# Attention and expert layer on eight cores: longer AV steps, numbers read in fours, loads and work lists in another order

## The diff under test

- A batch of `av` is eight key tiles, where it was four or eight (in the last phase 8, 4, 4 instead of 4, 4, 4, 4): 13 batches instead of 21.
- The ten transposes ahead of `dev:1` go, and `dev:1` stands ahead of `center` in PE's list.
- The load of key chunk 1 goes first, `xq` moves from ScalarE's queue to third place in SyncE's, and the rotary constants (`two` up to the mask) go ahead of chunks 2 to 4.
- The expert weights load in nine pieces as before, the first four ahead of all maxima. The other five, which followed the maxima of phases 0 to 4 one by one, now follow those of phase 4 (one), 5 (two) and 6 (two). They signal five semaphores instead of nine.
- Expert numbers are read into registers in aligned groups of four when the first of a group is needed.
- All four lists are in a new order, and some tasks change engine: the four evacuations `rows:0,2`, `rows:0,3`, `rows:1,0`, `rows:1,1`, the low part of chunk 2 and `aT:0` to VectorE; `x2l:0` to GpSimd; some `hT` to ScalarE; the 32 copies of expert weights are dealt out anew.

```diff
-SPIN = {("dev", 1): 10, ("K", 0): 2}
+SPIN = {("K", 0): 2}
...
-CUTS = {KEYS[0]: (4, 8), KEYS[1]: (4, 8, 16)}
-LAST_CUTS = (4, 8, 12, 16)
+CUTS = {KEYS[0]: (8,), KEYS[1]: (8, 16)}
+LAST_CUTS = (8, 12, 16)
...
-FIRST_LOADS = 4
+FOUR = 4
+LOADS = (4, 0, 0, 0, 0, 1, 2, 2, 0)
...
 PE_ORDER = """
-center@6 dev:1@0 K:0@6 dev:2@1 K:1@2 K:2@0 dev:3@1 V:1@6 rows:0,0@2 rows:0,1@1 rows:0,2@3 rows:0,3@4 dev:4@5 rows:1,0@4 rows:1,1@0 rows:1,2@1
+dev:1@6 center@0 K:0@6 K:1@0 dev:2@1 K:2@6 V:1@2 rows:0,0@1 rows:0,1@3 rows:0,2@0 rows:0,3@4 dev:3@5 dev:4@0 rows:1,0@4 rows:1,1@5 rows:1,2@1
...
 DVE_ORDER = """
-stats:0 var:1 rope:0 sum:0 var:2 rope:1 sum:1 rope:2 sum:2 max:0 var:3 max:1 max:2 max:3 max:4 max:5 whole:0,0 max:6 whole:0,1 var:4 whole:0,2 mt:0
+stats:0 var:1 rope:0 sum:0 rope:1 sum:1 var:2 rows:0,2 rows:0,3 rope:2 sum:2 rows:1,0 rows:1,1 lo:2 max:0 max:1 var:3 max:2 max:3 max:4 max:5 max:6
...
+        def expert_of(engine, kind, a, b, numbers):
+
+            first = b // FOUR * FOUR
+            if (a, first) not in numbers:
+                if kind not in weighted_kinds:
+                    weighted_kinds.add(kind)
+                    weights_in(kind, NLOAD // 2)
+                _, numbers[a, first] = nc.values_load_multi_w_load_instructions(
+                    number[0:1, a, first:first + FOUR], engines=[engine], min_val=0, max_val=NE - 1,
+                    skip_runtime_bounds_check_because="...")
+            return numbers[a, first][b - first]
...
+            load_turned(1)
             sp.dma_start(one[:, 0:O_WO], one_in[:, 0:O_WO]).then_inc(s["w_in"], 16)
-            load_turned(1)
+            sp.dma_start(xq[:], xq_in).then_inc(s["xq_in"], 16)
             load_turned(0)
-            load_turned(2)
             sp.dma_start(two[:, 0:T_MASK], two_in[:, 0:T_MASK]).then_inc(s["tab_in"], 16)
-            for n in range(3, NCH):
+            for n in range(2, NCH):
                 load_turned(n)
...
-            for k in range(FIRST_LOADS):
-                load_experts(k)
-            for f in range(len(PHASES)):
-                max_to_queries(f)
-                if FIRST_LOADS + f < NLOAD:
-                    load_experts(FIRST_LOADS + f)
+            for f, n in enumerate(LOADS):
+                if f:
+                    max_to_queries(f - 1)
+                for k in range(sum(LOADS[:f]), sum(LOADS[:f]) + n):
+                    load_experts(k)
...
-                for k in range(NLOAD):
-                    engine_of[kind].wait_ge(ew_in_s[k], 16)
...
-                taken(act, "rows", n - 2, NG - 1)
+                written(act, "rows", n - 2, NG - 1)
```

More of the change, by code:

```diff
@@ L135 @@
[L135 to L138, removed]
@@ L143 @@
[L143 to L146, removed]
@@ L147 @@
[L147 to L150, removed]
@@ L151 @@
-hT:1,1@4 wT:1@0 over:1@1 turned:1,0@2 gu:1,2@3 down:0,5@6 down:1,0@2 gu:1,3@1 turned:1,1@6 overw:1@0 gather:1,2@2 combine:0 hT:1,2@3 hT:1,3@0 part:5@1
-gu:1,4@6 down:1,1@2 down:1,2@3 gu:1,5@4 down:1,3@6 turned:1,2@2 combine:1 combine:2 hT:1,4@3 hT:1,5@0 combine:3 down:1,4@6 down:1,5@0 combine:4
-combine:5
+dev:1@6 center@0 K:0@6 K:1@0 dev:2@1 K:2@6 V:1@2 rows:0,0@1 rows:0,1@3 rows:0,2@0 rows:0,3@4 dev:3@5 dev:4@0 rows:1,0@4 rows:1,1@5 rows:1,2@1
+rows:1,3@6 max:0@4 max:1@5 max:2@3 rows:2,0@1 rows:2,1@4 rows:2,2@6 max:3@1 max:4@5 max:5@3 V:2@4 max:6@6 max:7@1 K:3@5 max:8@6 max:9@0 K:4@2 V:3@1
@@ new lines @@
+max:10@6 V:4@3 max:11@4 max:12@0 max:13@1 max:14@6 max:15@5 rows:2,3@4 scores:0@0 scores:1@3 scores:2@4 scores:3@1 scores:4@0 scores:5@6 rows:3,0@3
+scores:6@4 scores:7@5 max:16@1 max:17@0 rows:3,1@3 max:18@6 scores:8@1 max:19@4 scores:9@5 scores:10@0 max:20@3 max:21@6 scores:11@1 scores:12@2
+max:22@5 scores:13@4 max:23@0 scores:14@3 scores:15@1 av:0 max:24@6 max:25@2 rows:3,2@0 max:26@3 rows:3,3@4 max:27@6 max:28@5 max:29@0 out:0@1
+max:30@2 rows:4,0@3 av:1 scores:16@6 max:31@0 scores:17@3 max:32@4 scores:18@2 scores:19@1 max:33@6 max:34@5 scores:20@0 rows:4,1@3 scores:21@2
@@ new lines @@
+scores:22@4 scores:23@1 max:35@6 max:36@0 max:37@2 scores:24@5 scores:25@1 rows:4,2@4 max:38@6 scores:26@3 max:39@0 out:1@5 av:2 scores:27@6 max:40@1
+max:41@2 scores:28@3 max:42@4 scores:29@0 scores:30@6 scores:31@5 rows:4,3@1 out:2@3 max:43@0 max:44@6 max:45@2 av:3 max:46@0 scores:32@6 out:3@4
+scores:33@5 max:47@2 max:48@1 scores:34@3 scores:35@0 max:49@6 scores:36@2 aT:0@4 max:50@5 max:51@3 scores:37@1 y:0@4 scores:38@0 max:52@2 scores:39@6
+scores:40@4 scores:41@1 scores:42@5 max:53@0 av:4 scores:43@6 x2T:0@1 scores:44@2 scores:45@3 max:54@4 max:55@5 max:56@0 scores:46@6 max:57@1
@@ new lines @@
+scores:47@2 sgate:0@4 max:58@6 max:59@0 max:60@5 av:5 scores:48@6 scores:49@0 scores:50@1 max:61@2 scores:51@3 lg:0@5 max:62@6 max:63@4 scores:52@0
+scores:53@2 scores:54@1 max:64@5 scores:55@6 max:65@3 max:66@4 sup:0@0 scores:56@1 max:67@5 scores:57@6 scores:58@2 av:6 max:68@6 count:0@4 rank:0@0
+scores:59@1 out:4@5 max:69@2 scores:60@3 scores:61@6 max:70@4 scores:62@0 scores:63@1 max:71@5 max:72@3 scores:64@6 scores:65@0 max:73@1 scores:66@2
+av:7 scores:67@6 max:74@0 out:5@2 scores:68@3 gather:0,0@4 max:75@6 max:76@1 scores:69@5 scores:70@0 before:0@2 scores:71@3 max:77@4 scores:72@6
@@ new lines @@
+scores:73@5 max:78@1 max:79@0 scores:74@2 gu:0,0@3 gu:0,1@6 av:8 scores:75@0 number:0@1 rpT:0@2 part:6@3 scores:76@6 scores:77@0 hT:0,0@1 scores:78@4
+scores:79@3 gather:0,1@5 scores:80@6 scores:81@0 scores:82@2 scores:83@3 scores:84@4 scores:85@5 scores:86@6 scores:87@1 scores:88@0 gu:0,2@2 av:9
+gu:0,3@3 scores:89@6 scores:90@1 wT:0@2 scores:91@4 turned:0,0@0 scores:92@6 scores:93@2 over:0@5 hT:0,1@1 scores:94@4 scores:95@0 out:6@6 av:10 av:11
+av:12 down:0,0@6 down:0,1@2 hT:0,2@0 out:7@1 gather:0,2@3 overw:0@6 aT:1@2 hT:0,3@0 part:0@1 y:1@6 gu:0,4@0 down:0,2@6 gu:0,5@1 down:0,3@2 x2T:1@0
@@ new lines @@
+turned:0,1@3 hT:0,4@4 lg:1@0 part:1@5 turned:0,2@6 sgate:1@3 rank:1@0 count:1@6 hT:0,5@1 sup:1@2 part:2@6 gather:1,0@0 part:3@4 before:1@1 down:0,4@6
+down:0,5@0 gu:1,0@3 gather:1,1@6 rpT:1@1 part:4@2 number:1@3 hT:1,0@4 gu:1,1@6 gu:1,2@3 gu:1,3@0 down:1,0@1 hT:1,1@6 wT:1@4 turned:1,0@5 over:1@1
+sdown turned:1,1@1 part:5@2 hT:1,2@3 gather:1,2@0 hT:1,3@6 overw:1@4 combine:0 down:1,1@0 gu:1,4@5 gu:1,5@6 down:1,2@3 down:1,3@4 combine:1
+turned:1,2@5 hT:1,4@6 hT:1,5@0 combine:2 combine:3 down:1,4@6 down:1,5@0 combine:4 combine:5
@@ L154 @@
 """
 ACT_ORDER = """
[L156 to L159, removed]
@@ L164 @@
-copy:1,4 tanh:1,2 copy:1,5 Y:1,0 wT:1 tanh:1,3 overw:1 gather:1,2 turned:1,1 tanh:1,4 Y:1,1 tanh:1,5 Y:1,2 Y:1,3 turned:1,2 Y:1,4 Y:1,5
+dev:1 center hi:0 dev:2 hi:1 dev:3 rows:0,0 hi:2 rows:0,1 rows:1,2 rows:1,3 rows:2,0 rows:2,1 rows:2,2 V:1 dev:4 V:2 V:3 V:4 hi:3 rows:2,3 exp:0 exp:1
+exp:2 exp:3 exp:4 rows:3,0 exp:5 exp:6 exp:7 rows:3,1 exp:8 exp:9 exp:10 exp:11 exp:12 exp:13 hi:4 exp:14 sums:0 rows:3,2 exp:15 rows:3,3 rows:4,0
+exp:16 exp:17 exp:18 exp:19 exp:20 exp:21 exp:22 exp:23 rows:4,1 sums:1 exp:24 exp:25 exp:26 rows:4,2 exp:27 sums:2 exp:28 exp:29 exp:30 exp:31 sums:3
@@ new lines @@
+rows:4,3 exp:32 exp:33 exp:34 exp:35 exp:36 exp:37 exp:38 exp:39 exp:40 exp:41 exp:42 exp:43 x2T:0 exp:44 exp:45 exp:46 exp:47 stanh:0 exp:48 exp:49
+exp:50 exp:51 exp:52 exp:53 exp:54 exp:55 sums:4 x2h:0 exp:56 exp:57 exp:58 exp:59 exp:60 exp:61 exp:62 exp:63 exp:64 route:0 exp:65 exp:66 sums:5
+exp:67 exp:68 gather:0,0 exp:69 exp:70 exp:71 exp:72 tanh:0,0 exp:73 exp:74 tanh:0,1 exp:75 exp:76 exp:77 rpT:0 exp:78 exp:79 exp:80 exp:81 exp:82
+exp:83 exp:84 exp:85 exp:86 tanh:0,2 sums:6 exp:87 exp:88 exp:89 exp:90 exp:91 exp:92 hT:0,1 exp:93 exp:94 exp:95 tanh:0,3 sums:7 Y:0,1 hT:0,2 overw:0
@@ L181 @@
-hidden:1,2 hidden:1,3 copy:1,8 hT:1,2 copy:1,9 copy:1,10 copy:1,11 hT:1,3 add:5 hidden:1,4 hidden:1,5 hT:1,4 hT:1,5 end
+stats:0 var:1 rope:0 sum:0 rope:1 sum:1 var:2 rows:0,2 rows:0,3 rope:2 sum:2 rows:1,0 rows:1,1 lo:2 max:0 max:1 var:3 max:2 max:3 max:4 max:5 max:6
+whole:0,0 max:7 whole:0,1 max:8 whole:0,2 var:4 mt:0 rope:3 max:9 max:10 max:11 max:12 whole:1,0 whole:1,1 whole:1,2 mt:1 max:13 max:14 max:15 rope:4
+max:16 max:17 max:18 max:19 max:20 whole:2,0 max:21 whole:2,1 max:22 max:23 whole:2,2 whole:3,0 mt:2 whole:3,1 max:24 max:25 max:26 max:27 whole:3,2
@@ new lines @@
+max:28 inverse:0 mt:3 max:29 max:30 out:0 max:31 max:32 max:33 max:34 max:35 max:36 max:37 max:38 whole:4,0 whole:4,1 inverse:1 whole:4,2 out:1 mt:4
+max:39 max:40 max:41 max:42 inverse:2 max:43 max:44 max:45 out:2 max:46 max:47 inverse:3 out:3 max:48 aT:0 max:49 y:0 max:50 max:51 stats2:0 whole:5,0
+max:52 whole:5,1 norm2:0 whole:5,2 mt:5 max:53 max:54 max:55 max:56 max:57 max:58 max:59 max:60 shalf:0 max:61 route:0,0 max:62 max:63 max:64 max:65
+route:0,1 whole:6,0 whole:6,1 whole:6,2 route:0,2 mt:6 route:0,3 route:0,4 shidden:0 max:66 max:67 max:68 cover:0,0 inverse:4 rp:0 route:0,5 out:4
@@ new lines @@
```

(75 more changed lines are left out.)

87 lines of the change are left out of this document (22 added, 65 removed).

## What the kernel has to compute

```python
def _L0_attn_ref(x, W_Q, W_K, W_V, W_O):
    Q, K, V = (proj(W_Q), proj(W_K), proj(W_V))      # 16 heads of 8
    Q = _apply_rope(Q, cos, sin)
    K = _apply_rope(K, cos, sin)
    scores = jnp.einsum('bhsd,bhtd->bhst', Q, K) / jnp.sqrt(jnp.float32(D_K))
    scores = jnp.where(causal[None, None], scores, -jnp.inf)
    attn = jax.nn.softmax(scores, axis=-1)
    out = jnp.einsum('bhst,bhtd->bhsd', attn, V)
    return jnp.einsum('bsd,ed->bse', out, W_O)

def _L0_ffn_ref(x, ...):
    scores = jax.nn.softmax(logits, axis=-1)
    topk_scores, topk_idx = jax.lax.top_k(scores, TOPK)
    h = jax.nn.silu(jnp.einsum('nd,ehd->neh', flat, gate_w)) * jnp.einsum('nd,ehd->neh', flat, up_w)
    expert_out = jnp.einsum('neh,edh->ned', h, down_w)
    ...
    out = out + jax.nn.silu(flat @ sgate_w.T) * (flat @ sup_w.T) @ sdown_w.T

x = x + _L0_attn_ref(_layernorm(x, axis=-1), ...)
x = x + _L0_ffn_ref(_layernorm(x, axis=-1), ...)
```

## Baseline

| | |
|---|---|
| median of 3 runs | 136.06 us (135.68 to 151.53) |
| the profiled execution, its own time | 136.6 us |
| its span, slowest of 8 cores | 134.5 us (132.1 to 134.5) |
| PE, PEld busy | 127.5 us (95%), 103.0 us (77%) |
| DVE, ACT, POOL busy | 103.2 us (77%), 81.4 us (61%), 56.2 us (42%) |
| chain that ended last | PE 82%; DMA 5%; POOL 5%; DVE 3%; issue 2%; ACT 1% |
| DMA | 9.87 MB, mean 73 GB/s |

### Its profile

One profiled execution on the slowest core, in us unless ns is written; L12 is line 12 of the kernel. 1 busy time (PEld: TensorE's weight loads), 2 busy tenths in 40 slices (PEclk: granted clock), 3 DMA queues, 4 the chain that ended last, 5 costly groups with the idle time before them and its releaser, 6 DMA issues.

```text
span 134.5 us, 4718 instructions; the slowest of 8 cores (132.1 to 134.5 us)
## 1 busy us (share of the span) xinstructions
PE 127.5 (95%) x1734; PEld 103.0 (77%) x1734; DVE 103.2 (77%) x325; ACT 81.4 (61%) x223; POOL 56.2 (42%) x125
## 2 busy tenths in 40 slices
PE   5999789999999699999999999999999999999993
PEld 5799666987778488777788778787887787777682
DVE  5209939999999968989999989695349998677520
ACT  3136889499885664876696276729921262495440
POOL 6308897638691735005304100839641300428000
PEclk9999999999999999999999999999999999999999
DMA  4999992081707254200000000000000000000000
GB/s 110 178 241 316 309 333 112 7 214 32 229 13 234 46 204 136 104 12 2 2 5 6 0 5 0 10 1 7 0 5 5 0 0 5 2 5 0 20 7 20
DMA packets 4614, 9.87 MB, mean 73 GB/s; under 512 B 1776, under 2 KB 2800, under 8 KB 4592
## 3 DMA queue, kind: packets, MB, share of 16 engines
q1 hardware_dynamic: 4448, 9.44, 24.4%
q10 hardware_dynamic: 144, 0.13, 0.3%
HBM read 9.31 MB, written 0.26 MB: 71 GB/s over the span
## 4 chain that ended last, share of the span: by engine, by line
PE 82%; DMA 5%; POOL 5%; DVE 3%; issue 2%; ACT 1%; POOLq 0%; DVEq 0%
PE ring L738 55%; PE acc L738 14%; PE ring L748 4%; DMA maxima<-mturned 4%; PE ring L793 3%; PE ring L933 2%; POOL prek L544 2%; PE ring L977 2%; DMA qbd<-maxima 2%; POOL qbd L554 1%; ACT square L620 1%; POOL rstd L512 1%; DVE pmax L1085 1%; PE ring L845 1%; DVE hot L1161 1%
## 5 line engine op out<-in xcount | busy, mean ns | idle before, releaser
L647 ACT ACTIVATE prob<-ring 128x512 f32<-128x512 f32 (+3 forms) x96 | 39.3, 481 | 13.9 <-PE ring L738 13.4
L1085 DVE TENSOR_REDUCE pmax<-ring 128x1 f32<-128x512 f32 x48 | 31.6, 681 | 1.8 <-PE ring L738 1.6
L738 PE MATMUL ring<-qbd,kst 128*128 128x512 f32 (+2 forms) x96 | 29.6, 377 | 1.3 <-DMA qbd<-maxima 1.3
L738 PE MATMUL ring<-kst,qbd 128*128 128x512 f32 (+1 forms) x80 | 27.8, 401 | 0.4 <-issue 0.2
L566 POOL TENSOR_SCALAR_AFFINE_SELECT prob<-prob 128x64 f32<-128x64 f32 x64 | 15.8, 257 | 26.0 <-ACT prob L647 24.6
L738 PEld LDWEIGHTS ring<-qbd,kst 128*128 128x128 f32 x96 | 16.5, 189 | 4.9 <-DMA qbd<-maxima 1.7
L1082 DVE CUSTOM_DVE_ANT_0 masked<-ring,two 128x256 f32<-128x256 f32 (+1 forms) x32 | 17.4, 547 | 2.2 <-PE ring L738 2.1
L738 PEld LDWEIGHTS acc<-prob,vext 128*9 128x9 f32 x768 | 15.5, 91 | 3.2 <-issue 2.3
L738 PE MATMUL acc<-prob,vext 128*9 128x128 f32 (+7 forms) x768 | 17.9, 242 | 0.0
L738 PEld LDWEIGHTS ring<-kst,qbd 128*128 128x128 f32 x80 | 14.1, 188 | 4.3 <-issue 0.8
L594 POOL COPY loose_w<-ew 128x384 f32 x14 | 7.4, 552 | 11.8 <-PE ring L738 11.8
(11 more groups left out here) (169 smaller groups left out, 227.6 us busy)
## 6 DMA issues: line engine op xcount, KB each, us to landing
ew<-ew_in SPq DMA_DIRECT2D x9, 768.0 KB, 5.7
xT<-xT_in SPq DMA_DIRECT2D x4, 256.0 KB, 6.7
two<-two_in SPq DMA_DIRECT2D x1, 304.0 KB, 7.8
one<-one_in SPq DMA_DIRECT2D x1, 208.5 KB, 3.0
three<-three_in SPq DMA_DIRECT2D x1, 162.0 KB, 8.0
two<-two_in SPq DMA_DIRECT2D x1, 130.0 KB, 6.5
xq<-xq_in ACTq DMA_DIRECT2D x1, 128.0 KB, 3.2
xT<-xT_in SPq DMA_DIRECT2D x1, 128.0 KB, 5.0
```

What stands on the lines that cost most here:

```text
L647: act.activation(prob[:, u % NPROB, :, col0(u):], scores[:, :, col0(u):], ACT.Exp, scale=SCALE).then_inc(read_sem("scores", u), 1)
L738: return nc.tensor.matmul(o, a, b, start=start, stop=stop, skip_group_check=True)
L1085: dve.tensor_reduce(found, bank("max", q)[:, 0:w], AX, ALU.max).then_inc(read_sem("max", q), 1)
```

## Expected

The prediction took PE to bound the kernel nearly everywhere, with VectorE close behind. From 136.06 us it took 1.1 us for the head and 0.7 us for AV, giving 134.3 us, range 131.8 to 136.3.

## On the chip

The kernel now needs 1.3% less time.

The changed kernel takes 134.61 us (median, 133.97 at the lowest) against 136.31 us for the kernel before, measured beside it. The ratio of the two is 0.987, with a 95% interval of 0.9835 to 0.9905: 1.8 us faster. Both medians hold one disturbed run each (147.47 and 151.53 us), which the ratio leaves out.

What follows compares the result with a forecast made beforehand.

Steps and rivals of the forecast that it cites:

- PE bounds nearly everywhere, VectorE close behind: Whole kernel: PE sets the time; from 60 to 90 us PE is busy 29.99 of 30 us, VectorE 28.09.
- The head, 1.1 us: Head: chunk 1 first, no ten transposes, earlier constants; first rotary product of keys and first maxima 1.1 us earlier.
- real matmuls in their place run at the lower rate: Head: matmuls replacing the ten transposes run at PE's lower clock too; transposes take about 0.21 us each, twice working matmuls.
- AV, 4 x 0.18 = 0.7 us: Attention: joining batches leaves 11 of 15 separate AV stretches on PE, each saving 0.18 us, 0.7 us in all.
- strongest way to the slower side: Attention: longer AV batches hold probability buffers, ScalarE and VectorE wait about 0.3 us in eight phases; head's gain lost, 137.8 us.
- Late expert loads, 0.0 us, as they end well before their use: Expert weight loads moved later: they end well before their use, so no term in the sum.
- The sum: Whole kernel: 136.06 us less 1.1 for the head and 0.7 for AV gives 134.3 us.

## Afterwards

### Why the time was foreseen, and two of its terms were not

**The main cause.** The gain of 1.8 us (ratio 0.987) is the new head together with the later expert loads. Put alone into the kernel before, these two give a ratio of 0.9884, 1.6 us. The whole new head alone gives 1.2 us (0.9909), the later loads alone 1.1 us (0.9919). All that is left, AV batches, later lists, tasks moved to other engines and register reads, is about 0.2 us, which the intervals don't tell from nothing.

**PE bounds nearly everywhere, VectorE close behind.** The prediction took PE's work as what sets the time. Between the maxima of phases 5 and 7 this held for the changed kernel: with 3.4 us of copies that serve nothing added to VectorE there, it lost 0.4 us (its mean core 1.0 us). VectorE was busy for 28.09 of 30 us there before and for 23.53 us after, and it was tempting to see its relief as the cause; this run speaks against it. In the head it did not hold: 2 us of PE's work taken out there gave nothing as long as the tasks behind it stayed where they were.

**The head, 1.1 us.** The size held and the way to it was incomplete. The prediction derived it from the first rotary product, through the load order, the dropped transposes and the earlier constants. With only the load order, the ten transposes and the first few list entries changed in the kernel before, that product came 1.1 us sooner and the kernel took 136.81 us beside 136.5 us: nothing. The first maximum stayed at 18.70 us, with the tasks between the two in their old places. The 1.2 us appeared when the rest of the head went in too, with evacuations of turned rows on VectorE, which had waited 2.07 us ahead of its first maximum, and with PE's real work set into the freed time; then the first maximum started at 17.67 us. Which of the two counted is not shown. With the ten transposes put back, the changed kernel lost 1.0 us, not their full 2.0: the eight records of deviations behind them run in 1.06 us instead of 1.91, which gives 0.9 us back. That part was foreseen, that real matmuls in their place run at the lower rate.

**AV, 4 x 0.18 = 0.7 us.** This step failed as a term of the sum. The 0.18 us came from recorded lengths, whose ends overlap with the neighbours. By the starts of its matmuls, AV took 16.82 us on the mean core before and 16.38 us with four stretches fewer and nothing else changed: 0.11 us each. With the new head and the late loads it is 16.61 us in the old 15 stretches and 16.46 us in the changed kernel's 11, so still less there. And merging alone in the old lists took 138.75 us, 2.3 us more than before: ScalarE's evacuation of sums waited 5.5 us instead of 3.2 for the later AV, and scores and maxima on PE grew by 2.0 us. The prediction's strongest way to the slower side was that longer batches hold the probability buffers longer and make ScalarE and VectorE wait, 137.8 us in all. For the merge alone its direction was right and its mechanism was not seen: no exponential waited for a buffer, the evacuation of sums waited for its AV. In the changed kernel that evacuation still waits 4.5 us, and the kernel is faster all the same. Cutting the batches again in the new lists took 139.5 us and priced no stretch either, as the places chosen for the extra stretches made waits of their own.

**Late expert loads, 0.0 us, as they end well before their use.** This step failed outright. What counted was not the loads' use but what they stood in the way of. The maxima of each phase go out to memory and back as queries by the same queue, and PE can't begin the phase's scores without them. In the kernel before, a load of 768 KB was issued behind the maxima of each of the first five phases, and the outward transfer of phase 3 took 3.1 to 5.1 us to land on the eight cores instead of 1.4. PE of four of the eight cores waited for returned maxima, 0.9 to 1.3 us in all, and the metric is the slowest core. With these loads alone moved behind later phases the kernel took 135.52 us, a ratio of 0.9919. The Trainium skill, page "DMA: Bandwidth & Descriptors", section "Queues, rings and completion order", says that SyncE owns one ring on each DMA engine and that there "descriptors are consumed in ring order". The trace agrees: on the slowest core the transfer took 5.0 us with the load ahead of it in the queue and 1.4 us without. The page of the kernel before shows both the expert loads and 1.3 us of PE's wait for the returned maxima; the prediction did not join them.

**The sum.** 134.3 us was forecast and 134.61 measured, and in part that was luck. The head was sized rightly. AV stood for 0.7 us where it and everything else that is left gave about 0.2, and the loads for nothing where they gave 0.3 us beside the new head and 1.1 us alone, by the ratios; the two errors nearly cancelled. The gains of head and loads seem to overlap (1.6 instead of 2.3 us), though the intervals nearly allow a full sum. Both bear on the waits for the maxima of phases 1 to 5, but no run takes them apart.

**What eats the rest of the gain.** In the changed kernel the maxima of phase 3 take 2.5 to 3.1 us to land on the eight cores and those of phase 7 2.0 to 2.5 us, where the kernel with only the new head and the late loads has 1.4 us for both. No packet of an expert load runs beside either; only in phase 6, on some cores, do the last packets of such loads still run beside the maxima. On every core a 16 KB packet of the queue that the profile calls "instruction" does, and one of the transfer's 16 parts lands 0.6 to 1.7 us after the other 15. In the eleven kept traces 391 of the 704 such transfers have neither an instruction packet nor a large packet of data beside them, and 390 of these landed within 1.6 us; in the one other a load's packets came later in its flight. No run moved the instruction packets, so this cause rests on their timing. Why they fall there in the changed kernel's lists is open. What it costs shows in the spans: against the kernel with only the new head and the late loads the mean core is 0.9 us faster and the slowest core, which alone counts, 0.1 us.

### What to carry to other kernels

A small transfer that an engine will wait for has to be looked up in the queue together with the bulk loads issued just ahead of it. A load that is early enough for its own use can still hold up something else, and on eight cores the slowest one pays. Such a transfer can also be held up by packets that the program never issued, and then by where it falls in time. Freed time in a head is worth something only if the lists put real work into it on the engine that bounds and the chain behind it follows. A merge that saves time on the bounding engine must be tested in the order it will run in: the same merge lost 2.3 us in the old lists.

### What the hardware showed that was not expected

- The granted clock is recorded as 1.00 (2.4 GHz) in the window from 0 to 6 us of the kernel before as of the changed one, yet the eight matmul records of the first deviations take 1.91 us when they start at 4.21 us, behind 2.8 us of transposes, and 1.06 us when they start at 6.25 us, behind 4.8 us of them. The Trainium skill, page "TensorE: Matmul & The Clock Gate", section "Part 1: The HAM clock gate (the "warmup" mystery)", names 1.2 GHz as the rate at which TensorE starts and 2.4 GHz once it has been kept busy. From start to start these matmuls take 0.213 us in the first case and 0.112 us in the second, a factor of 1.9. That agrees; the granted clock in the windows does not show it.
- A transfer of 16 KB that lands in 1.4 us alone took 3.1 to 5.1 us on the eight cores of one execution with 768 KB issued 0.8 to 1.4 us ahead of it.
- The same transfer took 2.5 to 3.1 us with no load near it and one 16 KB instruction packet of 0.9 to 1.4 us beside it: 15 of its 16 parts landed within 0.23 us, the last 1.05 to 1.65 us after them.
